# A decoder of two layers on one core: the first norm's fills, the order of its two batches, the engine that cuts the first operands, and the place of one product are changed

### Which function is being tuned?

```python
x = x + L0_attn(layernorm(x), ...)
x = x + L0_xattn(layernorm(x), ctx_768, ...)
x = x + L0_ffn(layernorm(x), ...)      # 8 experts, top 2, and 2 shared ones, GELU
x = x + L1_attn(...); x = x + L1_xattn(...); x = x + L1_ffn(...)

def L0_attn(h, ...):                    # 16 heads of 8; causal and meta: 4 heads of 32
    q, k, v = h @ Wq + bq, h @ Wk + bk, h @ Wv + bv
    scores = q @ k.T / sqrt(8) * sigmoid(h @ cg_W + cg_b + (cons_vec @ am_W + am_b))
    ctx = softmax(scores) @ v
    ctx = 0.3 * ctx + 0.7 * mha(h, ca_Win, ca_bin, ca_Wout, ca_bout)
    meta = mha(ctx, mc_Win, mc_bin, mc_Wout, mc_bout)
    ctx = (1 - META_W) * ctx + META_W * meta
    return ctx @ Wo + bo
```

### Which lines change?

The steps that it makes:

- GpSimd clears the wide value tile first, then waits until both batches are normalised, and clears the gated value tile and sets the last rows of `k_wide` after that.
- TensorE runs 22 filler products, turns batch 0, makes the gate sums, runs 4 fillers and projects; batch 1 is turned after the fourth item.
- The first two operands are cut by VectorE (`prologue_vector`), the others by GpSimd as before. Batch 1's turned tiles are copied by VectorE after that.
- ScalarE's casts and the DMAs of the first operand stand ahead of the third item's work.
- The meta product of batch 1 (step W) is made at the end of the first block, between 4 and 6 fillers; the load of the sigmoid table stands with step TURN2.

```diff
--- before.py
+++ after.py
@@ -743,25 +743,39 @@
                                            in0=K.ps[:, bank, 0:cols], scalar=it["bias"], in1=K.gate[:, 0:cols],
                                            op0=ALU.add, op1=ALU.mult).then_inc(self.f_by_dve, 1)
 
-    def split(self, eng, ops, first=0, end=None):
-
-        for m, n in list(enumerate(self.cut))[first:end]:
-            it = self.items[n]
-            slot, cols = m % self.slots, it["cols"]
-            full, rest = self.full[:, slot, 0:cols], self.rest[:, slot, 0:cols]
-            eng.wait_ge(self.part1_done, m + 1)
-            if it.get("gated"):
-                eng.wait_ge(self.f_by_dve, self.number(n, lambda x: x.get("gated")))
-            else:
-                eng.wait_ge(self.f_by_act, self.number(n, lambda x: x["kind"] in "qk" and not x.get("gated")))
-            if it["parts"] == 2:
-                ops.tensor_tensor(self._part(n, 1), full, as_f32(self._part(n, 0)), ALU.subtract) \
-                    .then_inc(self.rest_done, 1)
-                continue
+    def cut_rest(self, eng, ops, m):
+
+        n = self.cut[m]
+        it = self.items[n]
+        slot, cols = m % self.slots, it["cols"]
+        full, rest = self.full[:, slot, 0:cols], self.rest[:, slot, 0:cols]
+        eng.wait_ge(self.part1_done, m + 1)
+        if it.get("gated"):
+            eng.wait_ge(self.f_by_dve, self.number(n, lambda x: x.get("gated")))
+        else:
+            eng.wait_ge(self.f_by_act, self.number(n, lambda x: x["kind"] in "qk" and not x.get("gated")))
+        if it["parts"] == 2:
+            ops.tensor_tensor(self._part(n, 1), full, as_f32(self._part(n, 0)), ALU.subtract) \
+                .then_inc(self.rest_done, 1)
+        else:
             ops.tensor_tensor(rest, full, self._part(n, 0), ALU.subtract).then_inc(self.rest_done, 1)
-            eng.wait_ge(self.rest_done, m + 1)
-            eng.wait_ge(self.part2_done, self.threes(n))
-            ops.tensor_tensor(self._part(n, 2), rest, self._part(n, 1), ALU.subtract).then_inc(self.part3_done, 1)
+
+    def cut_last(self, eng, ops, m):
+
+        n = self.cut[m]
+        it = self.items[n]
+        if it["parts"] == 2:
+            return
+        rest = self.rest[:, m % self.slots, 0:it["cols"]]
+        eng.wait_ge(self.rest_done, m + 1)
+        eng.wait_ge(self.part2_done, self.threes(n))
+        ops.tensor_tensor(self._part(n, 2), rest, self._part(n, 1), ALU.subtract).then_inc(self.part3_done, 1)
+
+    def split(self, eng, ops, first):
+
+        for m in range(first, len(self.cut)):
+            self.cut_rest(eng, ops, m)
+            self.cut_last(eng, ops, m)
 
     def threes(self, n):
         return self.number(n, lambda x: x["kind"] in "qk" and x["parts"] == 3)
@@ -1081,6 +1095,12 @@
             if self.stk.items[b].get("meta") is not None:
                 pe.wait_ge(self.c_ready, self.stk.items[b]["meta"] + 1)
             self.stk.pe_project(pe, b)
+            if b == self.stk_prologue - 1:
+                self.ln.turn(pe, 1)
+        if kind == "W":
+            pe.wait_ge(*self.read(("D", b, 0)))
+            nc.tensor.matmul(ps[:, self.FILL_BANK, :], self.W["L0_attn_mc_Wout"][:, :],
+                             self.ft_a[:, b * S:(b + 1) * S], start=True, stop=True).then_inc(self.wide.n["meta_done"], 1)
         if kind == "X":
             if bank is not None:
                 self.slot_free(pe, step)
@@ -1120,7 +1140,7 @@
             self.wide.scalar(act, b, i, self.own_bank.get(i, self.bank_of.get(step)))
             if i == WideCross.NORM:
                 self.K.nc.scalar.activation(self.K.warm[:, :], self.K.eps[:, :], ACT.Exp)
-            if i == WideCross.FIRST:
+            if i == WideCross.TURN2:
                 self.K.nc.scalar.activation(self.K.warm[:, :], self.K.eps[:, :], ACT.Sigmoid)
         elif kind == "F":
             act.wait_ge(self.pv_done, self.pv_at[b, TPB - 1] + 1)
@@ -1136,7 +1156,7 @@
         K, nc = self.K, self.K.nc
         kind, b, i = step
         if kind == "P":
-            self.stk.dve_read(dve, b)
+            self.prologue_vector(dve, b) if b < self.stk_prologue else self.stk.dve_read(dve, b)
         if kind == "X":
             if i == WideCross.NORM:
                 dve.wait_ge(*self.read(("D", b, 2)))
@@ -1172,6 +1192,22 @@
             nc.vector.tensor_tensor(tiles, tiles, product.rearrange("p (t d) -> p t d", d=D),
                                     ALU.add).then_inc(self.mix_read_dve, 1)
 
+    def prologue_vector(self, dve, item):
+
+        K, nc, stk = self.K, self.K.nc, self.stk
+        if item == 0:
+            stk.cut_rest(dve, nc.vector, 0)
+        elif item == 2:
+            stk.dve_read(dve, 2)
+            stk.cut_last(dve, nc.vector, 0)
+            stk.cut_rest(dve, nc.vector, 1)
+        elif item == 3:
+            stk.cut_last(dve, nc.vector, 1)
+            dve.wait_ge(*self.cleared)
+            stk.dve_read(dve, 3)
+            dve.wait_ge(self.ln.turned, NT)
+            nc.vector.tensor_copy(K.h_ft[:, HALF:2 * HALF], K.ps[:, self.ln.banks[1], :]).then_inc(self.ln.h_by_dve, 1)
+
     def extra_sync(self, sp, step):
         kind, n, _ = step
         if kind == "Q":
@@ -1225,7 +1261,7 @@
         q_or_k("q", "mc_Wq", b, wide_q, 32, 2, h=c_ft, meta=b)
         q_or_k("k", "mc_Wk", b, wide_k, 32, 2, h=c_ft, meta=b, filled=(made_wide, 1))
         v_of("mc_Wv", b, v4, 32, h=c_ft, meta=b)
-    PROLOGUE = 4
+    PROLOGUE, PROLOGUE_CUTS = 4, 2
     stk = Stacks(K, "stk0", items, 2, stack_buffers(sb, "0", 2, st),
                  lambda n: 2 + n if n < PROLOGUE else att.bank_of["P", n, 0])
 
@@ -1286,8 +1322,9 @@
         extras.setdefault(at, []).append(("X", 0, step))
     extras["after", ("E", len(jobs) - 1, 0)] = [("X", 0, X.TURN2)]
     extras["after", ("T", len(jobs) - 1, 0)] = [("X", 0, X.LOW), ("X", 0, X.RAW)]
-    extras["end"].append(("X", 0, X.FIRST))
-    prologue += [(kind, n, 0) for kind in "QL" for n in range(PROLOGUE)]
+    extras["end"] += [("K", 4, 7), ("W", 1, 0), ("K", 6, 7), ("X", 0, X.FIRST)]
+    prologue[2:2] = [("Q", 0, 0)]
+    prologue += [("Q", 2, 0), ("L", 0, 0), ("L", 2, 0)]
     bufs = (*attention_buffers(sb, "0", st), tok_a, tok_b, ft_a, c_ft)
     att = GatedAttention(K, stk, PROLOGUE, bufs, jobs, 2, prologue, extras, (held,), W, col, row, wide)
 
@@ -1302,7 +1339,10 @@
     gate_ready, gate_sum = K.sem("gate_ready"), K.sem("gate_sum")
     late_loaded = K.sem("late_loaded")
     att.ln = ln
+    jobs[0].after = [*jobs[0].after, (ln.h_by_dve, 1)]
+    att.cleared = (made_v, 5)
     att.late_loaded = (late_loaded, 16 * (len(packed) - 3))
+    FIRST_BUSY = 22
     squares = packed[0][0]
     x_tiles = A["x"].rearrange("b (t p) d -> p (b t) d", p=P)
 
@@ -1345,24 +1385,29 @@
                                          base=0, pattern=[[-1, P]], channel_multiplier=1))
             fill_stack(nc.gpsimd, k16, 1).then_inc(made_k, 1)
             filled = Chain(pool, made_v)
+            clear_v(nc.gpsimd, filled, v4, 32)
+            filled(nc.gpsimd.memset(K.inv[:, :], 1.0))
+            pool.wait_ge(ln.xn_ready, NT)
             clear_v(nc.gpsimd, filled, v16, 8)
-            clear_v(nc.gpsimd, filled, v4, 32)
-            nc.gpsimd.memset(K.inv[:, :], 1.0).then_inc(made_v, 1)
             pool.wait_ge(made_v, 5)
             nc.gpsimd.memset(wide_k[96:128, :, :, :], 1.0).then_inc(made_wide, 1)
             pool.wait_ge(made_wide, 1)
-            stk.split(pool, nc.gpsimd)
+            stk.split(pool, nc.gpsimd, PROLOGUE_CUTS)
 
         @block.tensor
         def _(pe):
             pe.wait_ge(w_ident, 3)
+            for _ in range(FIRST_BUSY):
+                nc.tensor.matmul(K.ps[:, att.FILL_BANK, 3 * P:4 * P], K.ident[:, :], K.ident[:, :], start=True, stop=True,
+                                 skip_group_check=True)
+            ln.turn(pe, 0)
             pe.wait_ge(w_loaded, 16 * 4)
             interleaved(nc, K.ps[:, 7, 0:1], W["L0_attn_am_W"], W["L0_attn_cons_vec"][:, :], PAIR_SIDES) \
                 .then_inc(gate_ready, 1)
             for at, sides in ((32, PAIR_SIDES), (64, STRIP_SIDES)):
                 interleaved(nc, K.ps[:, 7, at:at + len(COLUMNS)], K.ident, packed[1][0][:, :], sides) \
                     .then_inc(gate_ready, 1)
-            ln.tensor(pe)
+            keep_busy(K, att.FILL_BANK, 4)
             ln.wait_half(pe, 0)
             att.tensor(pe)
 
@@ -1380,9 +1425,6 @@
             nc.vector.tensor_copy(K.by_strip[:, :], K.ps[:, 7, 64:64 + len(COLUMNS)])
             summed(nc.vector.tensor_tensor(gate_bias[:, :], K.ps[:, 7, 0:1], col_at["L0_attn_am_b"], ALU.add))
             summed(nc.vector.tensor_tensor(gate_bias[:, :], gate_bias[:, :], col_at["L0_attn_cg_b"], ALU.add))
-            dve.wait_ge(ln.turned, NT)
-            nc.vector.tensor_copy(K.h_ft[:, HALF:2 * HALF], K.ps[:, ln.banks[1], :]).then_inc(ln.h_by_dve, 1)
-            dve.wait_ge(made_v, 5)
             att.vector(dve)
 
 
@@ -1439,7 +1481,7 @@
```

(9 more changed lines are left out.)

### What did one profiled run look like?

One profiled execution on the slowest core, in us unless ns is written; L12 is line 12 of the kernel. 1 busy time (PEld: TensorE's weight loads), 2 busy tenths in 40 slices (PEclk: granted clock), 3 DMA queues, 4 the chain that ended last, 5 costly groups with the idle time before them and its releaser, 6 DMA issues. The chain is left out here.

```text
span 692.3 us, 9379 instructions
## 1 busy us (share of the span) xinstructions
PE 581.7 (84%) x3281; PEld 316.5 (46%) x3281; DVE 418.8 (60%) x859; ACT 383.8 (55%) x682; POOL 94.7 (14%) x99
## 2 busy tenths in 40 slices
PE   2379899989999687999999996389888857977978
PEld 1112233322333544889998984011222145445756
DVE  8268577567731744645653236878998076537664
ACT  2246867667666356657564430357898713774611
POOL 7200200100001003600000000597000000003000
PEclk9759999999999998999999996568999889997999
DMA  5324200543071502000000000000000002000000
GB/s 157 91 37 57 73 21 2 70 64 52 2 305 26 66 1 94 27 1 1 1 1 3 13 0 1 0 1 1 2 2 2 0 1 94 6 1 0 1 17 15
DMA packets 14785, 22.68 MB, mean 33 GB/s; under 512 B 3524, under 2 KB 9908, under 8 KB 14356
## 3 DMA queue, kind: packets, MB, share of 16 engines
q1 hardware_dynamic: 12916, 15.54, 11.3%
q10 hardware_dynamic: 1824, 6.55, 2.5%
HBM read 9.99 MB, written 0.52 MB: 15 GB/s over the span
## 5 line engine op out<-in xcount | busy, mean ns | idle before, releaser
L536 DVE TENSOR_REDUCE negmax<-ps 128x2 f32<-128x1024 f32 x96 | 113.9, 1221 | 41.0 <-PE ps L467 40.5
L583 ACT ACTIVATE probs<-ps 128x512 f32<-128x512 f32 x192 | 105.9, 598 | 38.6 <-PE ps L486 36.7
L583 ACT ACTIVATE probs_q<-ps,score_scale 128x512 f32<-128x512 f32 x128 | 78.1, 687 | 14.7 <-PE ps L486 13.1
L1857 PEld LDWEIGHTS ps<-experts,hid 128*128 128x128 f32 x640 | 82.7, 191 | 6.9 <-issue 1.0
L1857 PE MATMUL ps<-experts,hid 128*128 128x128 f32 x640 | 84.0, 275 | 0.0
L536 DVE TENSOR_REDUCE negmax_q<-ps 128x2 f32<-128x1024 f32 x64 | 74.7, 1219 | 6.1 <-PE ps L467 5.6
L1934 ACT ACTIVATE hid<-ps 128x512 f32<-128x512 f32 x80 | 47.0, 598 | 48.0 <-PE ps L864 47.9
L864 PE MATMUL ps<-experts,wfc 128*128 128x512 f32 x156 | 49.3, 424 | 0.0
L467 PE MATMUL ps<-gated 64*128 64x512 bf16 x128 | 29.2, 428 | 20.3 <-DMA gated<-parts 9.2
L2028 DVE SCALAR_TENSOR_TENSOR x_tok<-ps,comb,x_tok 128x128 f32<-128x128 f32 x64 | 18.0, 344 | 43.2 <-PE ps L1857 43.2
L500 PE MATMUL ps<-probs_q,v_q 128*32 128x512 f32 x256 | 43.3, 674 | 0.0
(11 more groups left out here) (382 smaller groups left out, 939.7 us busy)
## 6 DMA issues: line engine op xcount, KB each, us to landing
q_wide<-parts SPq DMA_DIRECT2D x12, 256.0 KB, 5.7
k_wide<-parts SPq DMA_DIRECT2D x12, 256.0 KB, 7.0
experts<-in_L_ffn_Wfc_dram ACTq DMA_DIRECT2D x1, 2560.0 KB, 9.5
experts<-in_L_ffn_Wproj_dram ACTq DMA_DIRECT2D x1, 2560.0 KB, 15.8
gated<-parts SPq DMA_DIRECT2D x18, 128.0 KB, 2.4
qs_x<-crossing SPq DMA_DIRECT2D x5, 256.0 KB, 3.0
w<-in_L_ffn_W_dram SPq DMA_DIRECT2D x1, 1024.0 KB, 5.3
square_weights<-in_squares_dram SPq DMA_DIRECT2D x1, 768.0 KB, 7.1
```

The source lines that it names most:

```text
L536: nc.vector.tensor_reduce(maxima, scores, AX.X, ALU.max, negate=True).then_inc(self.a_max_done, 1)
L583: nc.scalar.activation(self.probs[0:size, g % self.P_SLOTS, :], ps[0:size, self.B_BANK + g % self.B_SLOTS, :], ACT.Exp, scale=scale).then_ ...
L1857: last = nc.tensor.matmul(K.ps[:, y_bank(g), i * P:(i + 1) * P], hid[:, m % SLOTS, i * P:(i + 1) * P], wproj[:, FT * e + f, :], start=(f = ...
```

### How long did it take before?

| | before |
|---|---|
| time, median of 3 runs | 698.66 us (698.02 to 702.86) |
| profiled execution, its own time | 694.07 us |
| its span | 692.3 us |
| PE busy | 581.7 us (84%) |
| DVE busy | 418.8 us (60%) |
| ACT busy | 383.8 us (55%) |
| POOL busy | 94.7 us (14%) |
| granted TensorE clock, mean | 0.924 |

### What was predicted before the run?

The prediction took the serial way to the first score product and the joint between attention and experts as the places to gain: 7.3 + 0.8 + 1.4 = 9.5 us, from 698.66 to 689.2 us, range 684.5 to 694.5.

### What happened to the run time?

Faster: a run takes 0.89% less time than it did.

| | before | after |
|---|---|---|
| time, median of 16 runs each | 695.62 us (693.23 to 711.76) | 690.75 us (685.69 to 693.97) |
| ratio of after to before | | 0.9911, 95% interval 0.9886 to 0.9936 |
| profiled execution: span, granted clock | 692.3 us, 0.924 | 691.9 us, 0.911 |

The kernel is faster by 0.9%, 4.4 to 7.9 us by the interval; the medians alone differ by 4.9 us. Some executions of one kernel run some per cent longer at a lower granted clock, and the ratios leave these out. The two profiled executions hardly differ (0.4 us): their spans say little, their stages much. The profiled execution after took 693.67 us, the second slowest of its 16, so what it lost need not be what the median lost.

What follows compares the result with a forecast made beforehand.

Steps and rivals of the forecast that it cites:

- 7.3 us for the first score product: Prologue: with the new order and shorter cuts, the first score product comes near 24.2 us instead of 31.47.
- projections that start near 11: Prologue: first batch turned by about 9 us, its projections starting near 11 instead of 15.91, about 5 us earlier.
- shorter cuts: Prologue: GpSimd's two subtractions per operand, 1.15 us each, become VectorE subtractions of 0.69 us.
- a tail of loads: Prologue: the loads between the last cut and the first score product stay at 3.94 us.
- The chain from projection to cut: Prologue: start of projections to last of four cuts, estimated at 9.3 us instead of 11.62; casts and gate unchanged.
- the normalisations are slow only because of GpSimd's fills: Prologue: second batch's four normalisations take 4.24 us beside GpSimd's fills, against 1.11 us with GpSimd idle.
- The way to the other side: VectorE's cuts collide with later fills, and idle time or fillers keep the first attention's clock low: 700 us; slower by over 1%, 0.02.
- an earlier start of the experts' block: Joint: the 1.28 us table load moves ahead; VectorE's subtraction or the filler products end last instead: 0.8 us gained.
- 1.4 us for the clock: Joint: meta product leaves the experts and fillers stand where TensorE idled; half of what the stretch could give back.
- the row it went by: Profile row for the five microseconds from 270 us at the joint: granted clock 0.50, 1.2 GHz.
- The two places: Where the change acts: the way to the first score product (7.3 us), and the first attention's joint with the experts (0.8 + 1.4).
- the attention would shift whole: First attention: limited by unchanged score products, maxima and exponentials, so it moves earlier by the whole 7.3 us.

### Why the prediction of 689.2 us came near, and which of its terms were wrong

**How near, and by what luck.** Forecast were 9.5 us off 698.66 us, the median of three runs; measured were 4.9 us off 695.62 us, the median of sixteen. The gain was forecast 4.6 us too large and the start 3.0 us too high, and the two errors cancel down to the 1.55 us by which 689.2 missed 690.75. The likeliest outcome by the forecast was faster by over 1%, with a chance of 0.72; measured were 0.9%, which had 0.26. The mechanism of the prologue was right, and what it left out came behind it.

**The main cause.** The kernel is faster because its prologue is shorter. The first score product starts 7.5 us earlier, at 23.97 us instead of 31.47, and most of the attention behind it shifts whole: the maximum of scores numbered 81, of 96, stands at 177.4 us instead of 184.7. Five more executions with the same prologue had the first score product between 23.0 and 24.1 us. With the end of the first block put back as it was (the meta product in the experts' block, no fillers, the table load last), the kernel still gained (ratio 0.988, 0.9786 to 0.9974). Each part that was undone alone is needed for the 7.5 us. Put back one at a time, in one trace each: GpSimd's fills beside the normalisations, 3.1 us later; the cuts on GpSimd, 3.8 us; no fillers ahead of the first turn, 1.9 us. These sum to 8.8, so they are not separate shares of the 7.5. The new order of the two batches was not undone alone, and its share is not known.

**The prologue: right in sum, wrong in its terms.** The forecast was 7.3 us for the first score product; it was 7.5. Its terms were 5 us from projections that start near 11, 2.3 us from shorter cuts, and a tail of loads, from the last cut to the first score product, that stays 3.94 us. The traces show 4.35 us (15.91 to 11.56), then 4.87 us (from the start of the projections to the end of the last cut 6.75 us, 11.56 to 18.31, instead of 11.62), and a tail of 5.66 us instead of 3.94, which costs 1.72. The chain from projection to cut was forecast at 9.3 us, 2.6 too long. The fillers' work was missed: twelve projection products took 5.23 us before and 2.80 after, and the 22 products ahead of the first turn, which are there for that, were costed as nothing. With these left out the twelve took 4.54 us and the chain 8.17 us, so 1.4 of the 2.6 us are theirs; the rest was not taken apart. The tail was missed the other way. ScalarE issues its six loads in 3.98 us, as before (3.91), but begins 1.35 us before the end of the last cut, where it was 1.85, so that the last is issued 2.63 us behind that cut instead of 2.06. And they land later: from the last issue to the score product it is 3.03 us instead of 1.88, and the median from issue to landing is 3.5 us, where it was 2.4. The loads of the kernel before in its timeline:

```profile
19.36 5.21 SPq L801 DMA_DIRECT2D gated<-parts  x6
...
25.68 3.91 ACTq L801 DMA_DIRECT2D gated<-parts  x6
```

The issues of ScalarE's loads, size and median time to landing, before and after:

```profile
gated<-parts ACTq DMA_DIRECT2D x6, 128.0 KB, 2.4
```

```profile
gated<-parts ACTq DMA_DIRECT2D x6, 128.0 KB, 3.5
```

They now start at 16.96 us, while SyncE is still issuing its own six (14.12 to 18.03 us); before, SyncE's six had been issued by 24.57 and ScalarE's began at 25.68. That the overlap makes them slower was not tried by itself, but the new prologue with its first cuts put back on GpSimd bears it out: there SyncE's six had been issued by 21.91 us, ScalarE's began at 21.99, the median was 2.4 us again and the tail 3.95 us.

**The fills.** That the normalisations are slow only because of GpSimd's fills was right: 1.11 us for four normalisations without them, 3.44 and 4.31 with them put back in the new order. In the kernel before, one normalisation began at 9.01 us and ended at 11.04, 0.08 us behind the fill beside it, where one alone takes 0.34 us:

```profile
9.01 2.03 DVE L107 TENSOR_SCALAR xn<-x_tok,mv,std 128x128 f32<-128x128 f32 x1
9.15 1.81 POOL L812 MEMSET v_wide<- 128x2048 f32 x1
```

By the Trainium skill, "SBUF — State Buffer", in the section "SBUF: two separate sides", VectorE in a mode that uses both ports and GpSimd take one pair of ports by an exclusive lock, and the other one waits in full; a VectorE operation with two SBUF inputs is in this only against a GpSimd operation that reads SBUF. The trace agrees with both: the normalisation above waited for the whole fill, and VectorE's cut of two SBUF operands at 14.12 us took 0.69 us beside the fill of 14.09 to 17.60 us, as the same operation does alone.

**The way to the other side did not come.** It was that VectorE's cuts collide with fills that now run later, and the 0.69 us of the cut beside the fill refute that. Its second half, a clock lower for longer in the first attention, did come in part: not in the stretch behind the prologue, where the clock was at half for 24 us (20.7 to 44.6) instead of 27 (24.3 to 51.6), but 200 us later.

**The end of the first block.** Forecast were 0.8 us for an earlier start of the experts' block and 1.4 us for the clock, 2.2 us in all; the 1.4 was an estimate, of which the row it went by (five microseconds at half clock, so at most 2.5 us to win) gives 1.25 as the half. From the last exponential of the first attention to the experts' GELU numbered 8 it took 24.12 us instead of 26.97 in the profile after, 2.85 us less, but 25.72 in a second execution of the same kernel, 1.25 us less, and 24.82 with this part changed alone, 2.15 us less. The split was wrong: in the profile after the block started 0.5 us later, because six fillers stand behind the meta product and end at 268.05 us, 1.3 us after VectorE's last work (266.78). In the second execution it started 2.1 us later, since the clock was at half from 266.3 to 269.7 us while the fillers and the product ran. Without the ten fillers the block started 0.46 us earlier than before the change, the clock was at half for 3.4 us, and the same stretch took 24.51 us in all, among the 24.1 to 25.7 us of eight executions with them. So no worth of the fillers shows, and what is left for the gain is the 1 us product moved out of the experts' start and the table load moved ahead; those two were not undone one by one.

**What the sum left out.** The two places give 7.5 and 1.3 to 2.9, together 8.8 to 10.4 us; 4.9 us were measured as a difference of medians, 4.4 to 7.9 by the interval. The step that failed is that the attention would shift whole: in the traces a good part of the gain is lost again where no line was changed. Between the maximum numbered 81 and the last exponential, before took 77.0 us at a granted clock of 1.00, after 80.8 us with 10 us of it at 0.50 (1.2 GHz), and a second execution of the same kernel 82.4 us. TensorE sat idle there before the fall: 2.57 us busy of 5 in the window from 220 us. The idle time is the same before (2.57 of 5 from 227 us), without a fall. Sixteen more fillers in those idle times brought the stretch to 77.3 and 77.2 us in two executions and the median from 689.88 to 686.12 us on one chip. On another chip the kernel with these fillers showed no gain over others without them (ratio 0.9928 beside 0.988 and 0.9849, with intervals that overlap). So the same idle times, 7.3 us earlier, now mostly cost the full clock. That the shift, and not chance, does this is not proven: of six further executions with a new prologue, or most of it, and no such fillers in the stretch, five lost 1.1 to 6.1 us there and one (that without the fillers at the end of the block) lost nothing; the two with the old prologue lost nothing. How much the median run lost there is not known either, as the profiled execution after was the second slowest of its 16.

Near the start the granted clock fell to half at 20.7 us, within TensorE's rest from 15.9 us to the first score product at 23.97. The Trainium skill, "TensorE: Matmul & The Clock Gate", section "What's actually happening", says that the throttled clock is the default state and activity releases it; the trace agrees with the direction.

**The rest.** From the experts' GELU numbered 79 to the end the same code took 283.4 us in the profile before, 289.4 in that after, and 282.4 to 291.7 in the others. It goes with the clock: in the eleven executions the shortest had 68 us of this stage at half clock, before 72, after 89, and the longest 96. The spread is larger than the whole gain and follows no part of the change, and why the clock is lower in one execution than in another stays open. It is why one profile of each cannot give the time: by spans the change was worth 0.4 us.

### What carries over to other kernels?

Measure a change of the prologue at a mark that every later stage follows, such as the first score product, and then check at later marks that the shift stays; here it held at 7.3 us for 150 us, and was 3.5 us at the last exponential and 3.1 at the start of the experts. In a chain of load, normalise, turn, project and cut, look for three things that are cheap to move: fills beside VectorE's fast modes, work on an engine whose queue still holds fills, and a cold TensorE. Where TensorE waits anyway, a few products into a spare bank can keep its clock, as they did in both traces with sixteen more of them, but count those that stand ahead of a barrier against it.

### What did the runs show of the hardware?

- TensorE's rate in the first microseconds can't be read from the granted clock. The windows of before say 1.00 from 8 to 24 us, while its products took twice the time (5.23 us for twelve, 2.80 for the same twelve after). In the profile after, the fillers of L1401 switched from 421 ns to 275 ns for each pass, of two per product, at about 7 us; in that without the fillers at the end of the block at about 5.6 us, though both had begun at 1.74 us, and the record of the clock shows no step there. So the same 22 fillers end up to about 1 us apart, and with them the first turn (9.26 us, or 8.35 with the cuts on GpSimd) and the first score product (23.97 us, or 23.14 without the fillers at the end).
- The time of all runs goes with the mean granted clock: of the 16 runs after, that at 0.925 took 685.69 us, the eight at 0.918 or 0.920 took 688.4 to 690.9, and those below 0.915 took 690.9 to 694.0.
